# A separate summing loop for the last chunk of two graph layers, with five accumulation banks in turn

## The chip, the cores and the metric

The kernel runs on one core of a Trainium2 chip. The metric is the device time of one execution in microseconds (us), the median of three runs. TensorE is called PE here, VectorE DVE, ScalarE ACT, GpSimd POOL, and SyncE, which issues the direct transfers, SP.

## The reference, cut to what matters

Two graph layers over 12500 nodes and 400000 edges; the edges come sorted by `dst`. The first (L0) is two message passes with sums by `src`, so their messages arrive in no order of the node they are summed into. The second (L1) sums by `dst`.

```python
def _seg_mean(x, idx, n):
    s = jax.ops.segment_sum(x, idx, num_segments=n)
    c = jax.ops.segment_sum(jnp.ones((idx.shape[0],), x.dtype), idx, num_segments=n)
    return s / jnp.maximum(c, 1.0)[:, None]

# L0, first pass ("layer 0" of the kernel)
w = _edge_weights(edge_attr, fc0_w1, fc0_b1, fc0_w2, fc0_b2)
x = node_attr[dst]
msg_s = jnp.einsum('ei,eij->ej', x, wa) * inv
msg_v = jnp.einsum('ei,eij,ec->ejc', x, wb, sh1) * inv
msg = jnp.concatenate([msg_s, msg_v.reshape(E, NV * 3)], axis=-1)
out = _seg_mean(msg, src, N)
...
# L0, second pass ("layer 1" of the kernel)
w = _edge_weights(edge_attr, fc1_w1, fc1_b1, fc1_w2, fc1_b2)
path_a = jnp.einsum('ei,eij->ej', s, wa)
path_b = jnp.einsum('eic,ec,eij->ej', v, sh1, wb) * float(1.0 / np.sqrt(3.0))
node1 = _seg_mean((path_a + path_b) * float(1.0 / np.sqrt(NS + NV)), src, N)
...
# L1 ("layer 2" of the kernel)
msg = jnp.einsum('ei,eio->eo', h_src, W_rel[rel_type]) * e
h_out = jax.ops.segment_sum(msg, dst, num_segments=n_nodes)
```

## The kernel before, in words

Layers 0 and 1 run in `conv_pass`. A *batch* is 640 edges (5 tiles of 128), a *turn* is 5 batches (slots u0 to u4), and there are 125 turns. In each turn the engines compute the messages (the main work), and POOL scatters them into a table in memory (`sorted0`, `sorted1`), in buckets of 256 nodes by `src`. The edges are cut into 5 *chunks* of 25 turns, and each chunk has buckets of its own. A chunk can be summed once all of its messages are scattered, so the sums of a chunk run beside the main work of the next one: the lag is `OFFSET` = 28 turns. The sums of the last chunk (turns 100 to 124 of the sums, batches 500 to 624) have no main work left beside them.

The sums of a turn work on 7 *entries* (a load of 640 rows of the table): `TAKEN = ((0, 1), (2,), (3, 4), (5,), (6,))` says that slots u0 and u2 take two entries each (a *pair*) and u1, u3, u4 one (a *single*). For a batch b:

- SP: `load_sorted` waits until batch b-5 is summed (`block_sums`), reads a row number into a register for each entry, and starts the load into `got`.
- ACT: `relative` computes `code` when the load has landed, `measure` computes `far`, and `find_which` (ACT's part) the last of 5 selection matrices of an entry.
- DVE: `find_which` makes the other 4 selection matrices of each entry (4 TENSOR_SCALAR into `which`). These are called W(b) below, or W(u0) by slot.
- PE: `sum_block` multiplies selection matrices by the loaded rows, 10 matmuls for an entry, into a bank of PSUM. It waits for W(b), for ACT's part, and for the adds of an earlier batch (`block_added`), so that the bank is free.
- DVE: `add_block` adds the bank into `sums`, one TENSOR_TENSOR for an entry, called A(b). Ahead of each it reads a column number into a register; behind the last it waits for its own completion and raises `block_added`.

The order on each engine is written by hand: `pipelined` takes a list of (lag, step), lag in batches, and goes through the five slots of a turn; turns whose steps are all active become a hardware loop, those at the ends are written out. In the sums DVE runs A(b-2), W(b) in layer 0 and A(b-3), W(b) in layer 1. ACT runs `relative`, `measure` of b and then `find_which` of b-1.

PSUM has 8 banks: 5 hold the weight products of the main work (`ps_w`), 1 `ps_in`, and in layer 0 one `ps_rank`. So the sums of layer 0 have one bank, and those of layer 1 two in the order `banks` = 0, 1, 0, 1, 0:

```python
banks = ((0, 0, 0, 0, 0), (0, 1, 0, 1, 0))[layer]
free_since = ((0, 0, 0, 0, 0), (0, 2, 1, 1, 1))[layer]
...
need(pe, block_added, batch - free_since[u])
```

The first line that matters in layer 0: the sum of batch b waits until batch b-1 has been added. After the sums, DVE folds `sums` (L1515 to L1520) and the node stage follows, on which layer 1 or layer 2 waits. Lines of the profile: L1289 the matmuls of the sums, L1492 W, L1502 the adds, L1505 the raising of `block_added`, L1174 the loads, L1368 `code`, L1374 `far`, L1381 ACT's part of `which`.

Of the kernel before, what the change touches and what calls it, by code (L numbers as in the profile page):

```python
# [27 lines left out]
P = 128  # L28
# [36 lines left out]
OFFSET = CT + 3  # L65
SR, SC = 125, E // 125
# [13 lines left out]
main_over = [False]  # L80


def pipelined(eng, steps, turns=TURNS, over=None):

    def turn_of(it, state):
        for u in range(U):
            for (lag, step), active in zip(steps, state):
                turn, slot = it + (u - lag) // U, (u - lag) % U  # L90
                if isinstance(turn, int) and not 0 <= turn < turns:
                    continue
                if active:
                    step(turn, slot)

    def state_of(it):
        first, last = zip(*((it + (0 - lag) // U, it + (U - 1 - lag) // U) for lag, _ in steps))
        if any(f < 1 <= l + 1 or f < turns <= l for f, l in zip(first, last)):
            return None
        if over and turns <= it < over:  # L100
            return None
        return tuple(0 <= f < turns for f in first)

    it, end = 0, turns + max((lag + U - 1) // U for lag, _ in steps)
    while it < end:
        main_over[0] = it >= turns
# [12 lines left out]
def build(nc, x, eaT, he, ev, indices, dst_cols, dst_first, meta, w1, b1, w2, bn0, bn1, ws, wa, basis, comp, out):  # L119
    ctx = ExitStack()  # L120
    with ctx:
# [946 lines left out]
        def conv_pass(layer, semaphores, bucket_sems, sums):  # L1068
# [23 lines left out]
            with ExitStack() as st:  # L1092
# [33 lines left out]
                def _(sp):  # L1126
# [32 lines left out]
                    def load_sorted(turn, u):  # L1159
                        batch = turn * U + u  # L1160
                        if u == 0:
                            if isinstance(turn, int):
                                for k in range(U):
                                    need(sp, scattered[k], 16 * G * min(turn + CT, TURNS))
                                    sp.sem_inc(passed)
                            elif not main_over[0]:
                                for k in range(U):
                                    need(sp, scattered[k], 16 * G * (turn + CT))
                                    sp.sem_inc(passed)
                        need(sp, block_sums, batch - U + 1)  # L1170
                        sp.sem_inc(passed)
                        for v in TAKEN[u]:
                            row = sp.value_load(entry_row[0:1, bass.ds(turn * V + v, 1)], min_val=0, max_val=E - GE)
                            sp.dma_start(got[:, v].rearrange("p g f -> p (g f)"),  # L1174
                                         table[bass.ds(row, GE), :].rearrange("(p g) f -> p (g f)", p=P)).then_inc(sorted_in[v], 16)
                    need(sp, preset, presets)
# [29 lines left out]
                def _(pe):  # L1206
# [71 lines left out]
                    def sum_block(turn, u):  # L1278
                        batch = turn * U + u
# [519 lines left out]
```

## Time and profile before

| what | value |
|---|---|
| time, median of 3 runs (lowest to highest) | 13364.23 us (13362.56 to 13365.14) |
| time of the profiled execution | 13358.99 us |
| its span, first to last instruction | 13357.1 us |
| PE, DVE, ACT, POOL busy | 71%, 81%, 55%, 68% |
| mean granted clock of PE | 0.874 of full speed |

The page cuts the span into 40 slices of 334 us. In the main work of layer 0 (slices 5 to 13) DVE is busy nine tenths, in that of layer 1 (19 to 27) eight. Where the last chunk is summed it is less, and POOL has nothing to do: in slices 14 and 15 (4341 to 5009 us, layer 0, with the node stage behind it) DVE shows 7 and 5 tenths and POOL 3 and 0; in slice 28 (9015 to 9349 us, layer 1) DVE shows 6 and POOL 0. The rows below look into these places. An entry of the timeline shows its start, how long it was busy, engine and line, and in brackets how long the engine had been idle and what ended that.

### The profile page before, as it was taken

What the parts mean: (1) busy time and instruction counts of PE and PEld (TensorE: products, weight loads), DVE (VectorE), ACT (ScalarE), POOL (GpSimd) and SP (SyncE); (2) the same over time, 40 slices, a digit from 0 to 9 for tenths busy, and PEclk for the clock granted to TensorE, in tenths of its full rate; (3) what the DMA queues carried; (4) which work ended last, traced back from release to release, by engine and by line L of the source; (5) the groups of instructions that cost most, each with busy time, mean ns of one, the idle gap of its engine ahead of it and who ended that gap; (6) DMA issues with size and microseconds to landing.
All of it is one profiled execution on the core that took longest, in us unless ns stands there. A gap on an engine that the chain in (4) does not pass through costs nothing. (4 is left out here: it accounts for less than half of the span.)

```text
span 13357.1 us, 333458 instructions
## 1 busy us (share of the span) xinstructions
PE 9529.8 (71%) x70993; PEld 5667.3 (42%) x70994; DVE 10800.3 (81%) x24073; ACT 7405.4 (55%) x20881; POOL 9048.4 (68%) x9389
## 2 busy tenths in 40 slices
PE   2888888888888526667777776762777777777776
PEld 2545555555555424444444444442233333333332
DVE  7788999999999757678888888886677777777776
ACT  0666777777777634446666666665333333333332
POOL 0677777777777307777777777770777777777775
PEclk8999999999999758888888888885888888888887
DMA  1333444444444213334343333331222222222221
GB/s 72 91 87 96 109 107 108 108 108 108 108 108 108 74 56 64 61 67 76 75 76 75 76 75 76 75 66 40 41 40 41 40 40 40 40 40 40 40 40 30
DMA packets 1487783, 942.28 MB, mean 71 GB/s; under 512 B 780995, under 2 KB 1395115, under 8 KB 1486267
## 3 DMA queue, kind: packets, MB, share of 16 engines
q1 hardware_dynamic: 1187672, 796.44, 26.2%
q0 software_dynamic: 300000, 144.60, 6.2%
q8 instruction: 41, 0.67, 0.0%
q14 instruction: 70, 0.57, 0.0%
HBM read 729.67 MB, written 210.18 MB: 70 GB/s over the span
## 5 line engine op out<-in xcount | busy, mean ns | idle before, releaser
L767 POOL DMA_INDIRECT rows_2w<-x_tab,idx_2w x3125 | 2955.9, 946 | 1321.3 <-issue 952.0
L1197 POOL DMA_INDIRECT sorted<-payload_0w,dest_0w x3125 | 3054.3, 977 | 1123.3 <-issue 1022.1
L1197 POOL DMA_INDIRECT sorted<-payload_1w,dest_1w x3125 | 3015.0, 965 | 991.5 <-issue 903.6
L816 PE MATMUL ps_w_2w<-rel_parts,onehot_2w 128*128 128x272 bf16 x9375 | 1917.3, 322 | 1004.8 <-DVE prod_2w L1011 936.5
L1242 PE MATMUL ps_w_1w<-w_sb,hid_1w 128*128 128x320 f32 x6250 | 2335.5, 531 | 30.6 <-DVE prod_1w L1430 29.5
L1242 PE MATMUL ps_w_0w<-w_sb,hid_0w 128*128 128x320 f32 x6250 | 2012.4, 453 | 339.9 <-DVE prod_0w L1430 277.6
L877 ACT ACTIVATE in_window_2w<-distance_2w,ones 128x640 f32<-128x640 f32 x625 | 517.4, 828 | 2323.8 <-PE ps_sum_2w L832 2323.7
L1242 PEld LDWEIGHTS ps_w_1w<-w_sb,hid_1w 128*128 128x128 f32 x6250 | 1390.2, 233 | 641.6 <-issue 314.0
L816 PEld LDWEIGHTS ps_w_2w<-rel_parts,onehot_2w 128*128 128x128 bf16 x9375 | 724.0, 105 | 1899.9 <-DVE prod_2w L1011 1082.7
L1011 DVE TENSOR_TENSOR prod_2w<-ps_w_2w,rows_2w 128x544 f32<-128x544 f32 x1250 | 1030.9, 862 | 588.1 <-DMA rows_2w<-x_tab,idx_2w 575.6
L832 PE MATMUL ps_sum_2w<-in_window_2w,msg_2w 128*32 128x128 f32 x6250 | 1433.1, 316 | 4.9 <-DVE msg_2w L1047 4.9
L1430 DVE TENSOR_TENSOR prod_1w<-ps_w_1w,rows_1w 128x640 f32<-128x640 f32 x1250 | 1230.1, 984 | 250.8 <-PE ps_w_1w L1242 246.2
L1242 PEld LDWEIGHTS ps_w_0w<-w_sb,hid_0w 128*128 128x128 f32 x6250 | 1089.7, 190 | 753.4 <-DVE prod_0w L1430 438.5
L1430 DVE TENSOR_TENSOR prod_0w<-ps_w_0w,rows_0w 128x640 f32<-128x640 f32 x1250 | 1232.4, 986 | 28.7 <-PE ps_w_0w L1242 19.1
L1447 DVE TENSOR_REDUCE msg_1w<-prod_1w 128x80 f32<-128x1600 f32 x625 | 1135.0, 1816 | 7.3 <-issue 0.3
L1447 DVE TENSOR_REDUCE msg_0w<-prod_0w 128x100 f32<-128x1600 f32 x625 | 1130.8, 1809 | 0.0
L872 ACT ACTIVATE distance_2w<-places,from_first_2w 128x128 f32<-128x128 f32 x3125 | 981.2, 389 | 110.9 <-DVEq L930 30.0
L1229 PE MATMUL ps_in_1w<-window_1w,reads_1w 128*128 128x32 bf16 x9375 | 341.3, 179 | 977.6 <-ACT reads_1w L1309 960.5
L1028 DVE TENSOR_REDUCE msg_2w<-prod_2w 128x85 f32<-128x1360 f32 x625 | 974.6, 1559 | 0.0
L1213 PE MATMUL ps_in_0w<-feat_0w,w_sb 128*96 128x320 f32 x2500 | 887.3, 437 | 109.2 <-ACT rows_0w L1332 95.7
L1289 PE MATMUL ps_block_0w<-got_0w,which_0w 128*128 128x85 bf16 x8750 | 502.3, 219 | 503.6 <-DVEq L1505 498.8
L1319 ACT ACTIVATE hid_0w<-ps_in_0w,b_sb 96x320 f32<-96x320 f32 x1250 | 651.1, 521 | 376.3 <-PE ps_in_0w L1213 306.0
(305 smaller groups left out, 15202.7 us busy)
## 6 DMA issues: line engine op xcount, KB each, us to landing
got_0w<-sorted SPq DMA_DIRECT2D x875, 120.0 KB
targets_0w<-short SPq DMA_DIRECT2D x625, 160.0 KB
targets_1w<-short SPq DMA_DIRECT2D x625, 160.0 KB
types_2w<-short SPq DMA_DIRECT2D x625, 160.0 KB
feat_0w<-eaT SPq DMA_DIRECT2D x625, 120.0 KB
hidden<-hid_0w SPq DMA_DIRECT2D x625, 120.0 KB
hid_1w<-hidden SPq DMA_DIRECT2D x625, 120.0 KB
got_1w<-sorted SPq DMA_DIRECT2D x875, 65.0 KB
```

Of the source, the lines that this page charges most:

```text
L767: nc.gpsimd.indirect_dma_start(out=rows[:, u, g, :], out_offset=None, in_=table, in_offset=bass.IndirectOffsetOnAxis(ap=idx[:, u, frm, g:g ...
L816: mm = nc.tensor.matmul(ps_w[:, g, 0:wcols], onehot[:, u, g * P:(g + 1) * P], rel_parts[:, k, :], start=k == 0, stop=k == 2)
L832: mm = nc.tensor.matmul(ps_sum[0:fw, u % 3, 0:P], msg[:, u, g, start:start + fw], in_window[:, u, g, :], start=g == 0, stop=g == G - 1)
L872: ins = nc.scalar.activation(distance[:, g * P:(g + 1) * P], places[:], ACT.Abs, bias=from_first[:, bass.ds(n * G + g, 1)], scale=-1.0)
L1011: nc.vector.tensor_tensor(prod[:, RING[u], g0:g1, :].rearrange("p g (j i) -> p g j i", i=ni), ps_w[:, g0:g1, 0:wcols].rearrange("p g (j i) ...
L1028: nc.vector.reduce_sum(msg[:, u, :, 0:nj], prod[:, RING[u]].rearrange("p g (j i) -> p g j i", i=ni), AX.X).then_inc(msg_ready if layer == ...
L1197: nc.gpsimd.indirect_dma_start(out=table, out_offset=bass.IndirectOffsetOnAxis(ap=dest[:, u, g:g + 1], axis=0), in_=payload[:, u, g, :], i ...
L1213: nc.tensor.matmul(ps_in[0:DH, 0:GE // 2], w1_sb[:], feat[:, u, c * (GE // 2):(c + 1) * (GE // 2)], start=True, stop=True).then_inc(hid_mm, 1)
L1242: mm = nc.tensor.matmul(ps_w[:, g, 0:W], hid[:, u, g * P:(g + 1) * P], w2_sb[:, layer, :], start=True, stop=True)
L1319: nc.scalar.activation(hid[0:DH, u, c * (GE // 2):(c + 1) * (GE // 2)], ps_in[0:DH, 0:GE // 2], ACT.Relu, bias=b1_sb[:]).then_inc(hid_read ...
L1430: nc.vector.tensor_tensor(prod[:, RING[u], g0:g1, :].rearrange("p g (j i) -> p g j i", i=ni), ps_w[:, g0:g1, 0:W].rearrange("p g (j i) -> ...
L1447: nc.vector.reduce_sum(msg[:, u, :, 0:nj], prod[:, RING[u]].rearrange("p g (j i) -> p g j i", i=ni), AX.X).then_inc(msg_ready if layer == ...
```

## The change

The sums of the last chunk of layers 0 and 1 become a second call of `pipelined` on each engine, which starts when the first call is over. `BESIDE` = 100 is the first turn of it. Its lags are its own: DVE runs W(b) and then A(b-2), in both layers; ACT runs `find_which` of b-1, then `relative` and `measure` of b. Its sums go into the five banks of `ps_w`, one for each slot, so that the sum of batch b waits for the adds of batch b-5. Ahead of its second call PE waits for the last multiplication that reads `ps_w`, and SP for all scatters (as the load of turn 100 did before). `pipelined` itself takes a first turn and a last turn for each step.

```diff
+BESIDE = TURNS - CT
...
-def pipelined(eng, steps, turns=TURNS, over=None):
+def pipelined(eng, steps, first=0, turns=TURNS):
+    steps = [(lag, step, ends[0] if ends else turns) for lag, step, *ends in steps]
...
-                    def load_sorted(turn, u):
+                    def load_sorted(turn, u, late=False):
                         batch = turn * U + u
-                        if u == 0:
-                            if isinstance(turn, int):
-                                for k in range(U):
-                                    need(sp, scattered[k], 16 * G * min(turn + CT, TURNS))
-                                    sp.sem_inc(passed)
-                            elif not main_over[0]:
-                                for k in range(U):
-                                    need(sp, scattered[k], 16 * G * (turn + CT))
-                                    sp.sem_inc(passed)
+                        if u == 0 and not late:
+                            for k in range(U):
+                                need(sp, scattered[k], 16 * G * (turn + CT))
+                                sp.sem_inc(passed)
                         need(sp, block_sums, batch - U + 1)
...
-                              + [(OFFSET * U + 4, load_sorted)],
-                              over=OFFSET + TURNS - CT + 1)
+                              + [(OFFSET * U + 4, load_sorted, BESIDE)])
+                    for k in range(U):
+                        sp.wait_ge(scattered[k], 16 * G * TURNS)
+                    pipelined(sp, [(0, load_late)], first=BESIDE)
...
+                    def sum_late(turn, u):
+                        need(pe, block_added, turn * U + u - U + 1)
+                        sum_into(ps_w[:, u], turn, u)
...
+                    pe.wait_ge(mult_done, 2 * NG)
+                    pipelined(pe, [(0, sum_late)], first=BESIDE)
...
+                    pipelined(act, [(1, find_which), (0, relative), (0, measure)], first=BESIDE)
...
+                    def add_late(turn, u):
+                        add_from(ps_w[:, u], turn, u)
...
+                    pipelined(dve, [(0, find_which), (2, add_late)], first=BESIDE)
```

In the rows below, `which_0w` is the tile of selection matrices (W), `sums_0w` the running sums (A, the add), `got_0w` the loaded rows, `ps_block_0w` the one bank of the sums before, and `ps_w_0w` the five banks of the weight products.

On PE, at the top of the loop that sums the last chunk of layer 0, before the change:

```order
L77 ISA [waits block_added_s0]
L77 ISA [waits sorted_in0_s0]
L1289 MATMUL ps_block_0w<-got_0w,which_0w 128x85 [waits which_ready_s0,which_act_s0]
L1289 MATMUL ps_block_0w<-got_0w,which_0w 128x85 x9
L77 REGISTER_ALU [waits sorted_in1_s0]
L1289 MATMUL ps_block_0w<-got_0w,which_0w 128x85 [waits which_ready_s0,which_act_s0]
```

and in the second loop now:

```order
L78 ISA [waits block_added_s0]
L78 ISA [waits sorted_in0_s0]
L1292 MATMUL ps_w_0w<-got_0w,which_0w 128x85 [waits which_ready_s0,which_act_s0]
L1292 MATMUL ps_w_0w<-got_0w,which_0w 128x85 x9
L78 REGISTER_ALU [waits sorted_in1_s0]
L1292 MATMUL ps_w_0w<-got_0w,which_0w 128x85 [waits which_ready_s0,which_act_s0]
```

The matmuls and the places of the waits are the same. What moved is the bank, and the value of `block_added` that is waited for: four batches less.

On DVE, in layer 0, the end of a turn of the loop before (the add of u3, then the pair W(u0) of the next turn, then the branch):

```order
L1502 TENSOR_TENSOR sums_0w<-ps_block_0w,sums_0w 128x2x85
L77 ISA x2
L1492 TENSOR_SCALAR which_0w<-span,code_0w 128x256 x4
L77 REGISTER_ALU
L1492 TENSOR_SCALAR which_0w<-span,code_0w 128x256 x4
L114 REGISTER_ALU
```

and the end of a turn of the second loop now (W(u4), then the two adds of u2, then the branch):

```order
L1498 TENSOR_SCALAR which_0w<-span,code_0w 128x256 x4
L78 REGISTER_ALU
L1511 ISA
L1511 TENSOR_LOAD entry_col
L1511 ISA x2
L1514 ISA
L1514 TENSOR_TENSOR sums_0w<-ps_w_0w,sums_0w 128x2x85
L1511 ISA
L1511 TENSOR_LOAD entry_col
L1511 ISA x2
L1514 ISA
L1514 TENSOR_TENSOR sums_0w<-ps_w_0w,sums_0w 128x2x85
```

The branch stood between W and an add, and stands now behind an add whose completion DVE waits for.

On DVE, in layer 0, the handover from the first call to the second (the adds of batches 498 and 499, then W of 500, 501 and 502, five entries, then the adds of 500):

```order
L1511 TENSOR_LOAD entry_col
L1511 ISA x2
L1514 ISA
L1514 TENSOR_TENSOR sums_0w<-ps_block_0w,sums_0w 128x2x85
L1511 TENSOR_LOAD entry_col
L1511 ISA x2
L1514 ISA
L1514 TENSOR_TENSOR sums_0w<-ps_block_0w,sums_0w 128x2x85
L1498 TENSOR_SCALAR which_0w<-span,code_0w 128x256 x20
```

Before, W(500) stood between the two adds; now nothing does, and three batches of W follow without an add.

## Rows read from the trace of the kernel before

**Rows 1.** Busy time while the last chunk is summed, in layer 0 and in layer 1

```profile
core 0: us, PE busy (x) PEld busy (x) DVE busy (x) ACT busy (x) POOL busy (x), PEclk, DMA share, GB/s
4542.00:4922.00 380.00, 145.28 (x1750) 124.35 (x1750) 205.97 (x869) 195.44 (x511) 0.00 (x0) 0.50 0.20 55
9009.00:9295.00 286.00, 85.83 (x1750) 75.42 (x1750) 188.63 (x862) 187.35 (x510) 0.00 (x0) 0.50 0.16 39
```

**Rows 2.** Waits in the last chunk of layer 0, 4542 to 4922: total, times, longest

```profile
PE ps_block_0w L1289 <- DVEq L1505: 234.2, 125, 2.4
DVE sums_0w L1502 <- PE ps_block_0w L1289: 106.1, 76, 2.0
```

**Rows 3.** Timeline of layer 0: one turn of the last chunk

```profile
4707.21 1.66 DVE L1492 TENSOR_SCALAR which_0w<-span,code_0w 128x256 bf16<-128x256 bf16 x8 [0.34 <-ACT code_0w L1368]
4709.67 1.59 PE L1289 MATMUL ps_block_0w<-got_0w,which_0w 128*128 128x85 bf16 x20 [1.63 <-DVEq L1505]
4712.14 0.34 DVE L1502 TENSOR_TENSOR sums_0w<-ps_block_0w,sums_0w 128x170 f32 x1 [1.65 <-PE ps_block_0w L1289]
4713.00 0.34 DVE L1502 TENSOR_TENSOR sums_0w<-ps_block_0w,sums_0w 128x170 f32 x1 [0.53 <-DVE sums_0w L1502]
4713.63 0.88 PE L1289 MATMUL ps_block_0w<-got_0w,which_0w 128*128 128x85 bf16 x10 [2.37 <-DVEq L1505]
4713.64 1.66 DVE L1492 TENSOR_SCALAR which_0w<-span,code_0w 128x256 bf16<-128x256 bf16 x8 [0.31 <-DVE sums_0w L1502]
...
4716.01 1.59 PE L1289 MATMUL ps_block_0w<-got_0w,which_0w 128*128 128x85 bf16 x20 [1.50 <-DVEq L1505]
```

**Rows 4.** Timeline of layer 1: one turn of the last chunk on DVE, and PE

```profile
9112.83 0.26 DVE L1502 TENSOR_TENSOR sums_1w<-ps_block_1w,sums_1w 128x96 f32 x1 [0.62 <-issue]
9113.43 1.66 DVE L1492 TENSOR_SCALAR which_1w<-span,code_1w 128x256 bf16<-128x256 bf16 x8 [0.34 <-DVE sums_1w L1502]
9115.31 0.26 DVE L1502 TENSOR_TENSOR sums_1w<-ps_block_1w,sums_1w 128x96 f32 x1 [0.22 <-issue]
...
9120.77 1.66 DVE L1492 TENSOR_SCALAR which_1w<-span,code_1w 128x256 bf16<-128x256 bf16 x8 [0.34 <-ACT code_1w L1368]
9122.34 0.25 DVE L1502 TENSOR_TENSOR sums_1w<-ps_block_1w,sums_1w 128x96 f32 x1
9122.90 0.88 DVE L1492 TENSOR_SCALAR which_1w<-span,code_1w 128x256 bf16<-128x256 bf16 x4 [0.31 <-DVE sums_1w L1502]
9124.39 0.26 DVE L1502 TENSOR_TENSOR sums_1w<-ps_block_1w,sums_1w 128x96 f32 x1 [0.61 <-issue]
...
9113.48 1.36 PE L1289 MATMUL ps_block_1w<-got_1w,which_1w 128*128 128x48 bf16 x30 [3.78 <-DVEq L1505]
9116.73 0.96 PE L1289 MATMUL ps_block_1w<-got_1w,which_1w 128*128 128x48 bf16 x20 [1.90 <-DVEq L1505]
```

**Rows 5.** Timeline of layer 1: W(u1), A(u4) of the last turn, written out

```profile
9285.03 0.87 DVE L1492 TENSOR_SCALAR which_1w<-span,code_1w 128x256 bf16<-128x256 bf16 x4 [0.31 <-DVE sums_1w L1502]
...
9286.09 0.26 DVE L1502 TENSOR_TENSOR sums_1w<-ps_block_1w,sums_1w 128x96 f32 x1 [0.18 <-issue]
```

**Rows 6.** A load of u2: the sum that frees it, its start, ACT behind it

```profile
4700.84 1.59 PE L1289 MATMUL ps_block_0w<-got_0w,which_0w 128*128 128x85 bf16 x20 [1.51 <-DVEq L1505]
...
L1174 SPq DMA_DIRECT2D got_0w<-sorted x1: 338/338/338, 4703.4 to 4703.4; - x1
...
4706.71 0.30 ACT L1368 ACTIVATE code_0w<-got_0w,entry_code 128x5 f32<-128x5 f32 x1 [0.87 <-DMA got_0w<-sorted]
```

**Rows 7.** Timeline of DVE: A(499) of layer 0, last add of layer 0, of layer 1

```profile
4541.85 0.34 DVE L1502 TENSOR_TENSOR sums_0w<-ps_block_0w,sums_0w 128x170 f32 x1
...
4921.17 0.34 DVE L1502 TENSOR_TENSOR sums_0w<-ps_block_0w,sums_0w 128x170 f32 x1 [1.96 <-PE ps_block_0w L1289]
...
9295.07 0.26 DVE L1502 TENSOR_TENSOR sums_1w<-ps_block_1w,sums_1w 128x96 f32 x1 [0.90 <-DVE sums_1w L1502]
```

More of the change, by code:

```diff
@@ L77, in need @@
     eng.wait_ge(sem, value)
-main_over = [False]
-def pipelined(eng, steps, turns=TURNS, over=None):
+def pipelined(eng, steps, first=0, turns=TURNS):
+    steps = [(lag, step, ends[0] if ends else turns) for lag, step, *ends in steps]
     def turn_of(it, state):
         for u in range(U):
-            for (lag, step), active in zip(steps, state):
+            for (lag, step, last), active in zip(steps, state):
                 turn, slot = it + (u - lag) // U, (u - lag) % U
-                if isinstance(turn, int) and not 0 <= turn < turns:
+                if isinstance(turn, int) and not first <= turn < last:
                     continue
@@ L96, in state_of @@
     def state_of(it):
-        first, last = zip(*((it + (0 - lag) // U, it + (U - 1 - lag) // U) for lag, _ in steps))
-        if any(f < 1 <= l + 1 or f < turns <= l for f, l in zip(first, last)):
-            return None
[L100 to L104, printed above, removed]
+        spans = [(it + (0 - lag) // U, it + (U - 1 - lag) // U, last) for lag, _, last in steps]
+        if any(f < max(first, 1) <= l + 1 or f < last <= l for f, l, last in spans):
+            return None
+        return tuple(first <= f < last for f, _, last in spans)
+    it, end = first, max(last + (lag + U - 1) // U for lag, _, last in steps)
     while it < end:
-        main_over[0] = it >= turns
         state, stop = state_of(it), it + 1
@@ L1278, in sum_block, with sum_into @@
                     def sum_block(turn, u):
-                        batch = turn * U + u
-                        need(pe, block_added, batch - free_since[u])
+                        need(pe, block_added, turn * U + u - free_since[u])
+                        sum_into(ps_block[:, banks[u]], turn, u)
+                    def sum_late(turn, u):
+                        need(pe, block_added, turn * U + u - U + 1)
+                        sum_into(ps_w[:, u], turn, u)
+                    def sum_into(bank, turn, u):
                         for v in TAKEN[u]:
@@ L1288, in sum_block @@
                                 for g in range(G):
-                                    mm = nc.tensor.matmul(ps_block[:, banks[u], at:at + ncols], which[:, v, g, h * P:(h + 1) * P],
+                                    mm = nc.tensor.matmul(bank[:, at:at + ncols], which[:, v, g, h * P:(h + 1) * P],
                                                           got_parts[:, v, g, 0:ncols], start=g == 0, stop=g == G - 1)
@@ L1495, in add_block, with add_from @@
                     def add_block(turn, u):
+                        add_from(ps_block[:, banks[u]], turn, u)
+                    def add_late(turn, u):
+                        add_from(ps_w[:, u], turn, u)
+                    def add_from(bank, turn, u):
                         need(dve, block_sums, turn * U + u + 1)
```

22 lines of the change are left out of this document (12 added, 10 removed).

## The prediction

> **What bounds the kernel now.** I read the busy shares of the span first, to find where no engine is full, then the windows over those places, then the waits in them, and last the timeline of one turn. The change touches only the sums of the last chunk, so the question is what sets the pace of a turn there.
>
> The windows [rows 1] hold 1750 matmuls each. A turn has 7 entries of 10 matmuls, so both are the 25 turns of the last chunk: 380 us in layer 0 and 286 us in layer 1, or 15.2 and 11.4 us a turn. In layer 0 no engine is near full: DVE 54% (205.97 of 380), ACT 51%, PE 38%, transfers 20%. In layer 1 DVE has 66%. POOL has nothing to do in either. The two together are 666 of 13357 us, 5%, and that is all the change can work on.
>
> Layer 0 is a chain through one bank. PE waits 234 us of the 380 for the raising of `block_added`, 125 times, once for each batch; DVE in turn waits 106 us for PE [rows 2]. In the timeline [rows 3]: the sum of u0 starts at 4709.67 and is busy 1.59; its first add starts at 4712.14, 0.88 us after; the second 0.86 later, at 4713.00; the sum of u1 starts at 4713.63, 0.29 after that add ends. A pair costs 3.96 us so. A single costs 2.38 (4713.63 to 4716.01). Twice 3.96 and three times 2.38 are 15.06, and the row of the window has 15.2: nothing else sets this turn. W(u2), which DVE starts at 4713.64, is hidden beside the sum.
>
> Layer 1 has two banks, and there DVE sets the turn although it shows 66%. In its rows [rows 4] no wait for PE stands before an add; the gaps are "issue" or DVE's own completion: 0.60 us from the start of an add to the start of the next W (9112.83 to 9113.43), 0.56 in the case at 9122.34. One turn is 11.56 us (9112.83 to 9124.39). Two things in it are not DVE's own. The first add of u0 starts at 9115.31, 1.88 us after the pair W started, while another pair W has its add after 1.57 (9120.77 to 9122.34). The sum of u0 could only start when A(u4) was done, at 9113.48; a pair of this layer takes 0.96 on PE (the row at 9116.73), and with the 0.88 from the end of a sum to its add this gives 9115.32. So 0.31 us a turn is still the bank. And W(u1) to A(u4) takes 1.49 (9122.90 to 9124.39) where the loop's branch stands between them, but 1.06 where the same two are written out without a branch [rows 5]: the branch costs 0.43.
>
> **The change part by part.** The same 175 entries of each layer are loaded, selected, multiplied and added; no instruction of any cost is added. What changes is what each waits for.
>
> *The ring of five.* The sum of b waits for the adds of b-5 instead of b-1 in layer 0. DVE runs W(b), A(b-2), so A(b-3) is done when W(b) is, and PE never waits for a bank. What is late next? Three candidates.
>
> DVE. Its turn is that of layer 1 without the 0.31: 11.25 us. Adds are longer in layer 0: 0.34 against 0.26, which shows only where DVE waits for the completion, in add to W: 0.64 (4713.00 to 4713.64) against 0.56 to 0.60, so 5 x 0.06 = 0.3. Add to add is the same, 0.86 here. This gives 11.55 us a turn in layer 0. Bounds: if a pair W holds its add back 1.88 rather than 1.57 and the branch costs twice as much behind an add, 11.55 + 0.62 + 0.43 = 12.6, not seen together in any row, so I end at 12.3; if the branch hides altogether, 11.1. I take 11.55, since every piece of it stands in a row of the saturated turn.
>
> The round trip of a load. A batch's rows are loaded once batch b-5 is summed. From the end of the sum at 4702.43 the load starts at 4703.4, and ACT takes the second entry of the pair at 4706.71 [rows 6]: 4.28 us. With the sum (1.59), ACT's `code` (0.30), the pair W (1.66) and 0.3 for the handing over I get 8.1 us around the ring of five batches, against 11.55: 3.4 us of slack. ACT's long waits for transfers are this slack, and cost nothing.
>
> ACT. It did the same 175 entries in 286 us in layer 1, busy 187 of them [rows 1], that is 7.5 us a turn. ACT's new order (its `which` of b-1 before it waits for the load of b) can only bring the sum forward. PE has 5.8 us a turn (145.28/25) at the granted clock of 0.50, the lower level; it could do twice the work and not be the bound, so a change of the clock would change nothing.
>
> *The sum lies early enough for its add.* In the tightest place A(u0) follows W(u2). Between the end of W(u0) and that add lie A(u3), W(u1), A(u4) and W(u2): 0.56 + 1.06 + 0.60 + 1.57 = 3.8 us, and the sum needs 0.2 + 1.59 + 0.88 = 2.7.
>
> *The handover in layer 0.* Before, W(500) ran beside the sum of 499. Now A(499) must be done first. A(499) starts at 4541.85 [rows 7], as it hangs on PE's chain, which is the same up to there; W(500) starts 0.65 later, at 4542.5. The end: 24 turns of 11.55 are 277.2; the last turn has no branch, and behind its last pair of adds A(623) and A(624) follow 0.86 apart and 0.34 long: 11.55 - 0.43 - 0.64 + 0.86 + 0.86 + 0.34 = 12.5. The last add then ends at 4542.5 + 277.2 + 12.5 = 4832.2 instead of 4921.17 + 0.34 = 4921.5. Layer 0 gains **89 us**. Each 0.1 us a turn is 2.4 us: 12.3 gives 71, 11.1 gives 100.
>
> *Layer 1.* The 0.31 goes; the branch moves from W-to-add to add-to-W and I leave it at 0.43. 24 x 0.31 = 7.4. At the handover A(498) and A(499) stand in a row (0.86 each) instead of between two W (1.06 + 0.56 - 0.87 = 0.75 each), about 0.5 lost at both ends together. Layer 1 gains **7 us**. Bounds: with the branch free 24 x 0.43 = 10 more, 17; with it doubled and W-to-add at its worst 24 x 0.3 the other way and nothing gained, -6.
>
> *SP's waits on the scatters and PE's wait on the last multiplication* stand at conditions that are met by then: turn 100's load waited for the same scatters before, and the last multiplication is two turns of sums earlier. Cost 0; if the loads started late the price would be at most one round trip, 4.3 us in each layer.
>
> The node stage follows the last add in the same way, and the last chunk lies on the path in both layers (all engines are below 70% there and the next layer needs its result), so the gain is kept in full. The profiled execution took 13358.99 us: 13358.99 - 89 - 7 = 13263. It lies 5.2 below the median of the runs, 13364.2, so the median to come is **13268 us**.
>
> **A rule beside the branch.** The rows give 0.43 us for the branch at the loop's end [rows 4, 5]. The Trainium skill, "Advanced Engine Details and Errata", section "Control Flow Timing", has about 108 ns for a compare-and-branch. By that figure a turn would be 0.32 shorter in layer 0 and in layer 1, an estimate of some 15 us less in all, 13253. The rows say that the turn's end costs more than the branch alone, and I stay with them; a cheaper turn's end is the first of the rivals.
>
> **The rivals.**
>
> *The branch hides (7%).* The turn's end now lies behind a wait of DVE, and register work may be cheaper there. For it: pair W hides all that stands behind it (1.57 is less than its own 1.66). Against: behind an add nothing runs that could hide it. Layer 0 gains 100, layer 1 gains 17: 13247.
>
> *Adds beside sums are slow, or the sum comes late (7%).* In the last chunk no add ever ran while PE wrote another bank, as PE always waited. If this holds each add or each sum back so that a turn of layer 0 takes 13.3 us, layer 0 gains 89 - 24 x 1.75 = 47 and layer 1 nothing: 13317. Against: a pair has 1.1 us of slack, singles more.
>
> *The round trip of the loads takes the place of the bank (4%), slower.* Its place is SP's wait for the sum of b-5. It sets the turn from a round of 11.55 us, and makes the kernel slower from 15.2 us in layer 0, with layer 1 then also over its 11.4: the 4.28 of rows 6 would have to become more than 11.4. Were it 12, the turns would be 15.8 in both: 24 x 0.6 + 24 x 4.4 = 120 us more, 13484. Against it: transfers are busy a fifth, and at the new pace would be a little over a quarter.
>
> *The change doesn't do what it says (3%).* The wait is put down to `block_added`, but were it ACT's part of `which`, which comes after the wait for the next load, five banks would help little: within 15 of 13364. Against: each sum starts 0.29 to 0.4 after an add ends.
>
> **How the numbers follow.** The forecast has 79%: 13268, its own range 13246 (both low bounds) to 13300 (12.3 us a turn in layer 0, -6 in layer 1). The first rival lies inside it. To leave out no more than 2 in 10 I go a little further up toward the second: 13246 to 13306. A measurement of this kernel can tell 0.2% (27 us) from no change. Faster by more than that: forecast and the first two rivals, 93%. Within it: 3%. Slower: 4%.
>
> **What would show it right or wrong.** In the changed profile: the 1750 matmuls of the last chunk of layer 0 in about 290 us, DVE at 70% there and ACT at 67%; in layer 1 about 280 us. PE's waits in layer 0 are for W, hardly for `block_added`. No add waits for PE in the loop. Pair W to add 1.6 in both layers. Add to W about 1.0 where the branch is, 0.6 elsewhere. ACT still waits for transfers, less. It would be wrong if adds wait for PE, if W waits for `code` behind a transfer, or if the main loops take another time, which I leave out of the sum.

## The result, and the profile after

The changed kernel takes 13240.5 us (median of 4 runs, 13237.6 to 13241.9), the kernel before beside it 13364.6 (4 runs): a ratio of 0.9907, 95% interval 0.989 to 0.9924. It is 124 us faster. The prediction was 13268, 27 us above, and its range ended at 13246, 5.5 us above the time. The profiled execution took 13241.2 us, its span is 13239.4.

To see where the 124 us come from I mark three moments in each profile: the start of the last scatter on POOL in a layer, the start of the fold on DVE that follows the last add (the first `tensor_tensor` on `flat`), and the end of the span. Between scatter and fold lies what I call the tail.

| us | before | after | difference |
|---|---|---|---|
| to the last scatter of layer 0 | 4504.6 | 4507.4 | +2.8 |
| tail of layer 0 | 417.1 | 313.5 | -103.6 |
| fold of layer 0 to last scatter of layer 1 | 4073.5 | 4079.1 | +5.6 |
| tail of layer 1 | 300.3 | 276.2 | -24.1 |
| fold of layer 1 to the end | 4061.6 | 4063.2 | +1.6 |

All of the gain is in the two tails; the median moved by 124 us, the two profiled executions by 118. The busy time of the same work, which [rows 1] showed for before, is now (start and end, length, busy us of PE, PE's weight loads, DVE, ACT and POOL, granted clock, share and rate of transfers):

```profile
4543.00:4821.00 278.00, 147.80 (x1750) 123.18 (x1750) 202.61 (x876) 191.75 (x509) 0.00 (x0) 0.51 0.28 75
8906.00:9176.00 270.00, 97.52 (x1750) 79.35 (x1750) 189.24 (x876) 197.53 (x524) 0.00 (x0) 0.50 0.18 43
```

The same 1750 matmuls take 278 us instead of 380 in layer 0 and 270 instead of 286 in layer 1. The busy time of the engines is nearly as it was; DVE comes to 73% and 70%, and the clock is at its lower level (0.50) as before. The waits of layer 0 in that stretch answer to [rows 2] (us in total, times, longest):

```profile
PE ps_w_0w L1292 <- DVE which_0w L1498: 127.0, 121, 2.4
ACT code_0w L1373 <- DMA got_0w<-sorted: 60.2, 65, 2.4
DVE which_0w L1498 <- DVE sums_0w L1514: 29.6, 86, 0.6
```

PE waits for the selections W, and for no bank: the 234 us for `block_added` are gone. No add waits for PE: the 106 us of [rows 2] are gone too. What DVE still waits for is almost only itself. One turn of layer 0 on DVE (start, duration, line, what, and in brackets the idle time ahead of it), where [rows 3] had PE and DVE taking turns:

```profile
4563.31 1.66 DVE L1498 TENSOR_SCALAR which_0w<-span,code_0w 128x256 bf16<-128x256 bf16 x8 [0.64 <-DVE sums_0w L1514]
4564.88 0.33 DVE L1514 TENSOR_TENSOR sums_0w<-ps_w_0w,sums_0w 128x170 f32 x1
4565.52 0.88 DVE L1498 TENSOR_SCALAR which_0w<-span,code_0w 128x256 bf16<-128x256 bf16 x4 [0.31 <-DVE sums_0w L1514]
4566.56 0.34 DVE L1514 TENSOR_TENSOR sums_0w<-ps_w_0w,sums_0w 128x170 f32 x1 [0.16 <-issue]
4567.20 1.66 DVE L1498 TENSOR_SCALAR which_0w<-span,code_0w 128x256 bf16<-128x256 bf16 x8 [0.31 <-DVE sums_0w L1514]
4568.78 0.33 DVE L1514 TENSOR_TENSOR sums_0w<-ps_w_0w,sums_0w 128x170 f32 x1
4569.31 0.34 DVE L1514 TENSOR_TENSOR sums_0w<-ps_w_0w,sums_0w 128x170 f32 x1 [0.20 <-DVE sums_0w L1514]
...
4572.61 0.33 DVE L1514 TENSOR_TENSOR sums_0w<-ps_w_0w,sums_0w 128x170 f32 x1 [0.17 <-issue]
4573.46 0.34 DVE L1514 TENSOR_TENSOR sums_0w<-ps_w_0w,sums_0w 128x170 f32 x1 [0.51 <-DVE sums_0w L1514]
4574.42 0.68 DVE L1498 TENSOR_SCALAR which_0w<-span,code_0w 128x256 bf16<-128x256 bf16 x3 [0.62 <-DVE sums_0w L1514]
```

The reader is to see three distances between starts. From W(u2) at 4567.20 the two adds of u0 follow at 4568.78 and 4569.31: 0.53 apart. The two adds of u2, at 4572.61 and 4573.46 behind the single W(u4), are 0.85 apart. The turn's end, from that last add to the next W(u0), is 0.96 against 0.64 elsewhere (4564.88 to 4565.52). The turn is 11.11 us here, as nearly all of them are; the one before it took 11.16 (W(u0) at 4552.15 and 4563.31). The forecast had 11.55.

The same turn in layer 1, of which [rows 4] showed the kernel before:

```profile
9152.41 1.66 DVE L1498 TENSOR_SCALAR which_1w<-span,code_1w 128x256 bf16<-128x256 bf16 x8 [0.61 <-ACT code_1w L1373]
...
9156.16 1.66 DVE L1498 TENSOR_SCALAR which_1w<-span,code_1w 128x256 bf16<-128x256 bf16 x8 [0.31 <-PE ps_w_1w L1292]
9157.73 0.25 DVE L1514 TENSOR_TENSOR sums_1w<-ps_w_1w,sums_1w 128x96 f32 x1
9158.27 0.26 DVE L1514 TENSOR_TENSOR sums_1w<-ps_w_1w,sums_1w 128x96 f32 x1 [0.28 <-DVE sums_1w L1514]
...
9162.27 0.26 DVE L1514 TENSOR_TENSOR sums_1w<-ps_w_1w,sums_1w 128x96 f32 x1 [0.59 <-DVE sums_1w L1514]
9163.14 1.07 DVE L1498 TENSOR_SCALAR which_1w<-span,code_1w 128x256 bf16<-128x256 bf16 x5 [0.61 <-ACT code_1w L1373]
```

It takes 10.73 us (9152.41 to 9163.14) where 11.25 was forecast, with the same two short distances: 0.54 from add to add of u0, 0.87 at the turn's end.

The handover and the end in layer 0, beside [rows 7]:

```profile
4542.45 0.34 DVE L1514 TENSOR_TENSOR sums_0w<-ps_block_0w,sums_0w 128x170 f32 x1 [1.95 <-PE ps_block_0w L1292]
4543.01 4.01 DVE L1498 TENSOR_SCALAR which_0w<-span,code_0w 128x256 bf16<-128x256 bf16 x20 [0.23 <-DVE sums_0w L1514]
...
4552.15 1.66 DVE L1498 TENSOR_SCALAR which_0w<-span,code_0w 128x256 bf16<-128x256 bf16 x8 [0.43 <-ACT code_0w L1373]
...
4820.42 0.34 DVE L1514 TENSOR_TENSOR sums_0w<-ps_w_0w,sums_0w 128x170 f32 x1 [0.89 <-DVE sums_0w L1514]
```

A(499) starts at 4542.45 and W(500) 0.56 later. W(500), W(501) and W(502) run as one row of 20 selections, since the first two have no add behind them. So the first turn takes 9.14 us (4543.01 to 4552.15), not a whole turn.

### The profile page after: what moved, and what is told of

Read it like the earlier page. It is cut to its first block and busy times, and to the rows that moved or that the text cites. A ratio compares the mean times of both kernels' runs of the same rounds, so it can differ in the third digit from the quotient of the medians.

```text
span 13239.4 us, 333234 instructions
## 1 busy us (share of the span) xinstructions
PE 9612.3 (73%) x70993; PEld 5705.1 (43%) x70994; DVE 10780.1 (81%) x24073; ACT 7408.2 (56%) x20881; POOL 9065.0 (68%) x9389
## 5 line engine op out<-in xcount | busy, mean ns | idle before, releaser
L1239 PE MATMUL ps_w_1w<-w_sb,hid_1w 128*128 128x320 f32 x6250 | 2373.4, 538 | 30.3 <-DVE prod_1w L1436 29.8
L829 PEld LDWEIGHTS ps_sum_2w<-in_window_2w,msg_2w 128*32 128x32 f32 x6250 | 466.9, 116 | 888.0 <-issue 881.3
```

The costliest lines, as they stand in the source:

```text
L829: mm = nc.tensor.matmul(ps_sum[0:fw, u % 3, 0:P], msg[:, u, g, start:start + fw], in_window[:, u, g, :], start=g == 0, stop=g == G - 1)
L1239: mm = nc.tensor.matmul(ps_w[:, g, 0:W], hid[:, u, g * P:(g + 1) * P], w2_sb[:, layer, :], start=True, stop=True)
```

## The experiments

Eight kernels ran, four on one chip and four on another, each set beside its own runs of the kernel before. All times are medians; "after" is the changed kernel, 13240.5.

| kernel | us | before beside it | ratio, 95% interval |
|---|---|---|---|
| old banks | 13359.1 | 13362.7 | 0.9998 (0.9988 to 1.0007) |
| old order | 13262.9 | 13362.7 | 0.9925 (0.9908 to 0.9941) |
| both columns read first | 13275.7 | 13362.7 | 0.9934 (0.9917 to 0.9951) |
| no wait for the own add | 13013.7 | 13362.7 | 0.9738 (0.9722 to 0.9755) |
| turns written out | 13184.3 | 13365.1 | 0.9863 (0.9847 to 0.988) |
| one selection less | 13216.2 | 13365.1 | 0.9886 (0.9869 to 0.9902) |
| before, no wait for the own add | 13179.6 | 13365.1 | 0.986 (0.9843 to 0.9876) |
| no wait, written out | 12973.1 | 13365.1 | 0.9707 (0.9691 to 0.9724) |

**Old banks: is it the ring?** The new loops and their order stay, only the banks are those of before:

```
     def sum_late(turn, u):
-        need(pe, block_added, turn * U + u - U + 1)
-        sum_into(ps_w[:, u], turn, u)
+        need(pe, block_added, turn * U + u - free_since[u])
+        sum_into(ps_block[:, banks[u]], turn, u)
     def add_late(turn, u):
-        add_from(ps_w[:, u], turn, u)
+        add_from(ps_block[:, banks[u]], turn, u)
```

> The changed kernel, but its second loops sum into the banks of before (one in layer 0, two in layer 1) and PE waits for the adds as before. Theory (the ring of five gives the gain; DVE's own pieces set the turn once it is there): a turn of the last chunk of layer 0 goes from 11.16 us back to 15.1, 24 x 3.95 = 95 us; in layer 1 the first add of u0 waits again for its bank, 0.3 a turn, 7 us. Time near 13342 (13330 to 13350). Rival (the new lags and the loop of its own carry a good part): the turn of layer 0 stays under 14 us, time under 13315.

Measured: 13359.1. The new loops and order alone gain nothing that can be told from zero; without the ring there is no gain. The timeline of layer 0, DVE and PE (PE's weight loads and other engines left out):

```profile
4706.50 0.33 DVE L1514 TENSOR_TENSOR sums_0w<-ps_block_0w,sums_0w 128x170 f32 x1
...
4707.13 0.88 PE L1292 MATMUL ps_block_0w<-got_0w,which_0w 128*128 128x85 bf16 x10 [1.64 <-DVEq L1517]
...
4708.88 0.33 DVE L1514 TENSOR_TENSOR sums_0w<-ps_block_0w,sums_0w 128x170 f32 x1 [0.87 <-PE ps_block_0w L1292]
```

The chain is back: add at 4706.50, sum at 4707.13, next add at 4708.88, a single's 2.38 as in [rows 3]. In layer 1 (turn 11.37, start to start of W(u0), 9061.93 to 9073.30) the same order of instructions gives

```profile
9065.67 1.66 DVE L1498 TENSOR_SCALAR which_1w<-span,code_1w 128x256 bf16<-128x256 bf16 x8 [0.31 <-DVE sums_1w L1514]
9067.58 0.26 DVE L1514 TENSOR_TENSOR sums_1w<-ps_block_1w,sums_1w 128x96 f32 x1 [0.25 <-issue]
9068.44 0.26 DVE L1514 TENSOR_TENSOR sums_1w<-ps_block_1w,sums_1w 128x96 f32 x1 [0.60 <-DVE sums_1w L1514]
```

From the pair W to the add of u0 it is 1.91, and 0.86 from that add to the next; the forecast took the second for DVE's own pace. With five banks the same two distances are 1.57 and 0.54. So the bank cost layer 1 0.66 us a turn in two places, 0.34 ahead of the first add, which was seen, and 0.32 ahead of the second, which the row puts down to DVE's own completion. The records of DVE's sequencer, which runs the register instructions, show how. These are the two reads of a column for u0 (nanoseconds; start of the first and of the second), both in layer 1, with the old banks and in the changed kernel:

```profile
L1511 DVEq TENSOR_LOAD <-entry_col x2: 302/308/314, 9066.8 to 9067.7; - x2
L1511 DVEq TENSOR_LOAD <-entry_col x2: 304/304/305, 9156.7 to 9157.5; - x2
```

In both the second read starts 0.8 to 0.9 us after the first. With the old banks the first stands behind the wait for the sum and starts 1.1 after W (9065.67), so that the second starts behind the start of the first add (9067.58). In the changed kernel the first starts 0.5 after W (9156.16), and the second starts before the first add does (9157.73), while DVE still makes selections.

**Old order: what did the other lags do?** The lags in the new loops are those of the old ones:

```
-pipelined(dve, [(0, find_which), (2, add_late)], first=BESIDE)
+pipelined(dve, [((2, 3)[layer], add_late), (0, find_which)], first=BESIDE)
-pipelined(act, [(1, find_which), (0, relative), (0, measure)], first=BESIDE)
+pipelined(act, [(0, relative), (0, measure), (1, find_which)], first=BESIDE)
```

> The changed kernel, but in the second loops DVE and ACT keep the order and the lags of before (DVE adds b-2, in layer 1 b-3, and then selects b; ACT takes relative, measure, then its part of which). Theory: the same instructions in the same circle, only the branch stands elsewhere: within 12 us of the changed kernel's 13240, turns of 10.8 to 11.4 us in both layers. Rival: the new order is worth the 28 us by which the forecast fell short, time 13265 or more.

Measured: 13262.9, 22 us slower than after, which I had not expected. It is all in layer 0 (tail 337.6 against 313.5; the turn is 12.05; in layer 1 it is 10.77, 0.05 from that of the new order):

```profile
4708.30 1.66 DVE L1498 TENSOR_SCALAR which_0w<-span,code_0w 128x256 bf16<-128x256 bf16 x8 [0.34 <-PE ps_w_0w L1292]
...
4709.32 1.66 PE L1292 MATMUL ps_w_0w<-got_0w,which_0w 128*128 128x85 bf16 x20 [1.17 <-DVE which_0w L1498]
...
4711.84 0.34 DVE L1514 TENSOR_TENSOR sums_0w<-ps_w_0w,sums_0w 128x170 f32 x1 [0.46 <-issue]
```

With A(b-2) ahead of W(b) only one W lies between a pair's own W and its add. The sum of the pair starts 1.02 behind its W, takes 1.66, and 0.86 later, at 4711.84, its add starts: DVE is back in a chain with PE. The pair of u2 shows the same (its sum ends at 4716.01, its add starts at 4716.88). So it happens twice a turn: from the single W ahead of such an add to the add it is 1.33 and 1.34, where a single W and its add were 1.04 apart. The second add of u0 now stands behind that single W too, and add to add is 0.85 instead of 0.53. The three come to 0.91 of the 0.94 us by which the turn is longer. ACT's order was changed in the same run, but PE waits in this tail for DVE's part of `which` alone (151 us, 123 times), and not for ACT's. So with the ring the lag is worth 22 us, and without the ring (old banks) nothing: the two parts of the change do not add up.

**Both columns read first: are the two adds of a pair held apart by the read of their column?** DVE reads a bucket's column (`value_load`) ahead of each add. Here both are read ahead of the first add:

```
+cols = [dve.value_load(entry_col[0:1, bass.ds(turn * V + v, 1)], ...) for v in TAKEN[u]]
-for v in TAKEN[u]:
-    col = dve.value_load(entry_col[0:1, bass.ds(turn * V + v, 1)], ...)
+for v, col in zip(TAKEN[u], cols):
```

> The changed kernel, but DVE reads the column numbers of a pair both ahead of its first add, in all loops. Theory (what the forecast missed is that behind a pair W the second register read is hidden, 0.54 from add to add instead of 0.86, and that the read is the whole of the difference): now the pair of u2 has 0.54 too, 0.3 us less in each of 50 turns of the last chunks, 15 us; in the main loops up to 0.2 for each of 400 pairs where DVE is the bound, 0 to 60 us. Time 13165 to 13228. Rival (the 0.54 comes from the length of W by itself, not from the read): add to add of u2 stays at 0.86, time 13240.

Measured: 13275.7, 35 us slower. The expectation fell, but the rows show the read itself:

```profile
4703.60 0.87 DVE L1498 TENSOR_SCALAR which_0w<-span,code_0w 128x256 bf16<-128x256 bf16 x4 [0.24 <-DVE sums_0w L1514]
4705.36 0.82 DVE L1514 TENSOR_TENSOR sums_0w<-ps_w_0w,sums_0w 128x170 f32 x2 [0.89 <-issue]
```

Behind a single W the first add now starts 1.76 after the W instead of 1.04, and the second 0.48 after the first (busy 0.82 for the two, 0.34 of it the last). So a read with the register operations around it costs 0.7 us when nothing hides it; the read itself is 0.30 us long (the TENSOR_LOAD above). It is only moved, and where it now stands nothing else can run; where it was, it ran beside the first add. Behind the pair W two reads are too much as well: the first add of u0 stands 1.97 behind W(u2) (4710.68 to 4712.65), not 1.58. The turn is 0.69 longer in layer 0 (11.80) and 0.54 in layer 1 (11.26), which over their turns is most of the 35 us.

**One selection less: is DVE's work the bound, or what its sequencer does?** In the last chunk's loops DVE runs a copy of `find_which` that leaves the selection for g = 0 out:

```
-for g in on_dve:
+for g in range(1, G - 1):
```

> In the last chunk's loops VectorE leaves out the selection for g = 0 of every entry, so part of the sums of the last 25 turns is computed from a stale selection matrix; all waits stay. Theory (VectorE is the bound in the new loops): seven selections of about 0.21 us go from each turn, 1.45 us, so turns of 9.7 (layer 0) and 9.3 (layer 1), 24 turns each: about 70 us less, 13,170 (13,155 to 13,190). Rival 1: the chain from sum to add, or ScalarE at 71% of the stretch, is nearly as late; then less than 30 us go and the time is over 13,210. Rival 2: a shorter run of selections no longer hides the two reads of the bank column, and some 0.3 us come back per pair: turn about 10.3, 13,195 to 13,210.

Measured: 13216.2, 24 us less, not 70. A turn of layer 0 is 10.6 us (10.58 here):

```profile
4574.84 1.26 DVE L1506 TENSOR_SCALAR which_0w<-span,code_0w 128x256 bf16<-128x256 bf16 x6 [0.62 <-ACT code_0w L1373]
...
4576.71 0.68 DVE L1506 TENSOR_SCALAR which_0w<-span,code_0w 128x256 bf16<-128x256 bf16 x3 [0.31 <-DVE sums_0w L1522]
4577.72 0.34 DVE L1522 TENSOR_TENSOR sums_0w<-ps_w_0w,sums_0w 128x170 f32 x1 [0.34 <-issue]
4578.37 1.27 DVE L1506 TENSOR_SCALAR which_0w<-span,code_0w 128x256 bf16<-128x256 bf16 x6 [0.31 <-ACT code_0w L1373]
4579.55 0.33 DVE L1522 TENSOR_TENSOR sums_0w<-ps_w_0w,sums_0w 128x170 f32 x1
4580.40 0.33 DVE L1522 TENSOR_TENSOR sums_0w<-ps_w_0w,sums_0w 128x170 f32 x1 [0.51 <-DVE sums_0w L1522]
...
4585.42 1.27 DVE L1506 TENSOR_SCALAR which_0w<-span,code_0w 128x256 bf16<-128x256 bf16 x6 [0.61 <-ACT code_0w L1373]
```

A single W of three starts its add 1.01 later (4576.71 to 4577.72); one of four took 1.04. A pair W of six has its second add 2.03 later (4578.37 to 4580.40); one of eight took 2.11. Taking 0.2 us of work away per entry changed neither by more than 0.08: both distances are set by the reads, one read for the first, two for the second. Only the first add behind a pair W moved, by 0.3 to 0.4, and add to add of u0 went back from 0.53 to 0.85. The 24 us lie in the range of the first rival, but neither PE nor ScalarE is the cause: no wait of DVE for `code` is longer than the 0.31 and 0.61 it also waits for itself. The mechanism of the second rival is the one in the rows, larger than I had priced it.

**Turns written out: what do the loop and its indices cost?**

```
-if state is None or stop - it < 3:
+if first or state is None or stop - it < 3:
```

This writes out every turn of the new loops; only they have a `first` above 0.

> All turns of the last chunk's loops are written out, with no branch and with indices as constants; every instruction and wait is the changed kernel's. Theory (the loop costs a branch and register arithmetic, as the written-out first turns suggest: 10.46 us a turn in layer 1 against 10.72 in the loop): the add-to-selection step at a turn's end, 0.95 us in the layer 0 loop, comes to the 0.64 of the other slots, and the turn of 11.16 comes to 10.3 to 10.8; over 24 turns of each layer 10 to 30 us together, so 13,210 to 13,230. Rival 1: the branch hides behind the adds and nothing is gained, 13,235 to 13,245. Rival 2: longer code has to be fetched and the engines wait for it, slower than 13,245.

Measured: 13184.3, 56 us less than after, below the range of the theory. The turn is 9.87 in layer 0 (4561.98 to 4571.85, the second row below being the start of the next turn):

```profile
4561.98 1.66 DVE L1498 TENSOR_SCALAR which_0w<-span,code_0w 128x256 bf16<-128x256 bf16 x8 [0.22 <-DVE sums_0w L1514]
...
4571.85 1.66 DVE L1498 TENSOR_SCALAR which_0w<-span,code_0w 128x256 bf16<-128x256 bf16 x8 [0.22 <-DVE sums_0w L1514]
4573.42 0.33 DVE L1514 TENSOR_TENSOR sums_0w<-ps_w_0w,sums_0w 128x170 f32 x1
4573.97 0.87 DVE L1498 TENSOR_SCALAR which_0w<-span,code_0w 128x256 bf16<-128x256 bf16 x4 [0.22 <-DVE sums_0w L1514]
4574.86 0.34 DVE L1514 TENSOR_TENSOR sums_0w<-ps_w_0w,sums_0w 128x170 f32 x1
```

Against the loop's turn: from add to W 0.55 in all five places (3.45 us in sum become 2.75), from a single W to its add 0.88 in three places (1.04 before). That is 0.70 + 0.48 = 1.18 of the 1.24 us. The turn's end alone is 0.41 of it. The rest is what the indices cost in every slot: the sequencer no longer works out the index of a read or a wait in registers ahead of it. The read itself is as long as before (0.30 us). Some turns take 10.1 us here, as DVE waits 0.57 for `code` in them: ACT is close behind.

**No wait for the own add.** After the adds of a batch DVE waits until its last add is done, to raise `block_added` for PE. Here it doesn't, and PE waits for the count of added entries, which each add raises itself:

```
-need(dve, entries_added, turn * V + TAKEN[u][-1] + 1)
-dve.sem_inc(block_added)
...
-need(pe, block_added, turn * U + u - U + 1)
+need(pe, entries_added, added_before(turn, u, U - 1))
```

and the same in the main loops, with their number of banks. `added_before` counts the entries of the batches up to that one.

> The changed kernel, but PE waits for the count of added entries, which each add raises itself, in place of the count of batches, so that DVE no longer waits for its own completion behind the adds of a batch, in all loops. Theory (DVE sets the turn, and each wait for its own completion is paid in full): from add to the next W 0.3 instead of 0.6 us, five times a turn, 1.3 us a turn, 50 turns: 65 us in the last chunks; in the main loops 0.2 for each of 1000 batches where DVE is the bound, up to 200 us. Time 13000 to 13180. Rival (another engine or the load's round trip stands close behind DVE): the turn stays within 0.4 us of 11.16, time 13220 or more.

Measured: 13013.7, 227 us less than after: 126 in layer 0's main part (last scatter at 4381.4), 64 in its tail (249.6) and 38 from there to the fold of layer 1. In the tail:

```profile
4502.47 0.33 DVE L1517 TENSOR_TENSOR sums_0w<-ps_w_0w,sums_0w 128x170 f32 x1
4502.72 0.86 DVE L1501 TENSOR_SCALAR which_0w<-span,code_0w 128x256 bf16<-128x256 bf16 x4
...
4509.37 0.34 DVE L1517 TENSOR_TENSOR sums_0w<-ps_w_0w,sums_0w 128x170 f32 x1 [0.51 <-DVE sums_0w L1517]
4510.00 1.66 DVE L1501 TENSOR_SCALAR which_0w<-span,code_0w 128x256 bf16<-128x256 bf16 x8 [0.29 <-ACT code_0w L1376]
```

From add to W it is 0.25 instead of 0.64, and 0.63 instead of 0.96 at the turn's end; the turn is 9.10 us (4500.90 to 4510.00), others up to 9.3. The 38 us of layer 1 are all in its tail; its main part took 4079.5, as before the edit (4079.1). The windows, one in layer 0's main part and one in the tail:

```profile
2000.00:3000.00 1000.00, 874.33 (x7233) 583.18 (x7231) 971.27 (x2330) 813.75 (x2366) 763.09 (x778) 1.00 0.44 113
4420.00:4620.00 200.00, 127.51 (x1537) 110.49 (x1535) 168.35 (x763) 169.72 (x458) 0.00 (x0) 0.50 0.35 94
```

DVE is busy 97% in the main part, where it is at 95% in the changed kernel, and does 5% more instructions (2330 against 2225) in the same 1000 us. In the tail DVE and ACT are both near 85%.

**The same without the ring.** The kernel before, with only that wait taken out in the same way:

> The kernel before, with only VectorE's wait for its own last add taken out (TensorE waits for the count of added entries). Theory (the wait costs VectorE some 0.35 us at each batch wherever VectorE sets the pace, and is part of the round from sum to add to the next sum where the bank is waited for): layer 0's main part 123 us shorter as with the ring, the tails 5 times 0.35 us a turn shorter, 44 us in layer 0 and 10 to 40 in layer 1, so 13,155 to 13,190. Rival 1: in the tails the event of the last add itself is what TensorE waits for, so they do not move, and only the main part gains: 13,240. Rival 2: the main part's gain needs the new loops, and the time stays above 13,300.

Measured: 13179.6, inside the range, but made up otherwise than I wrote: layer 0's main part 125 us (last scatter at 4379.7), its tail only 20 (397.2 against 417.1), not 44, and layer 1 38. In the tail of layer 0:

```profile
4571.00 0.34 DVE L1505 TENSOR_TENSOR sums_0w<-ps_block_0w,sums_0w 128x170 f32 x1 [0.65 <-DVE sums_0w L1505]
4571.25 1.65 DVE L1495 TENSOR_SCALAR which_0w<-span,code_0w 128x256 bf16<-128x256 bf16 x8
...
4586.00 0.34 DVE L1505 TENSOR_TENSOR sums_0w<-ps_block_0w,sums_0w 128x170 f32 x1 [0.65 <-DVE sums_0w L1505]
```

DVE goes on 0.25 after its add, but the turn is still 15.00 us (15.15 before): one bank between PE and DVE sets it, as the first rival had it. So the ring gains 166 us on top of that edit (13179.6 to 13013.7) and 124 where the wait stays: once the chain through the bank is gone, the wait is on the path.

**Both together.** The kernel without the wait and with the turns written out:

> The changed kernel without VectorE's wait for its own last add (TensorE waits for the count of added entries instead), and with the last chunk's turns written out. Theory (without the wait ScalarE and VectorE are both near 85% of the stretch, and what is left is a chain through both): the written-out turns give little more, 0 to 15 us below the 13,014 of the loop without the wait: 13,000 to 13,014. Rival (the branch and the registers are on the path of both engines): 9.2 us a turn come to 8.6, some 30 us less, 12,985.

Measured: 12973.1, 41 us below the loop without the wait, more than the rival's 30. It is the fastest version, 2.9% below the kernel before. In its tail of layer 0 DVE and ACT are both over 90%:

```profile
4420.00:4520.00 100.00, 68.66 (x850) 59.01 (x848) 90.93 (x424) 92.44 (x254) 0.00 (x0) 0.53 0.41 106
```

I had taken the 85% of both as a limit of a chain between them; at least a part of it was the loop.

## Why the prediction was wrong, by its own steps

The profiled sum had 96 us of gain by the last adds, and 118 came. Layer 0 gave 101 instead of 89, since the fold stands at 4820.9 and not behind 4832.2; layer 1 gave 18.5 instead of 7 (9295.5 - 9176.2, less layer 0's 100.8); the rest lost 1.6. The other 6 us of the 28 are the step from a profile to the median.

- **The ring of five, what bound layer 0 and what is late next: right.** PE's 234 us for `block_added` and the adds' 106 us for PE are gone, and DVE sets the pace. The run with the old banks gives back all of it (fold of layer 0 at 4922.7, before 4921.7).
- **DVE's turn, 11.55 us: the step that failed.** It came to 11.11. A distance was carried over from rows 3 and 4 that was not DVE's own. "Add to add is the same, 0.86 here" holds behind a single W, but behind the pair W it became 0.53 in layer 0 and 0.54 in layer 1. The second read of a column stood, in the kernel before, behind a wait of the first add for its sum, and began only then; with the sum there in time it runs ahead beside eight selections. The old-banks run shows the 0.86 coming back with the bank and nothing else changed, and the records of the two reads show that it is the second read that starts late. In layer 1 I had seen the bank in the 1.88 and missed that it was also in the 0.87 behind it: 0.32 us a turn, 8 us in each layer.
- **The branch, 0.43 wherever it stands: too much.** At its new place it costs 0.32 (0.96 against 0.64) in layer 0 and 0.30 (0.87 against 0.57) in layer 1, about 3 us in each layer. The two pieces together, 0.33 and 0.11, are the 0.44 us by which a turn of layer 0 is shorter than forecast (11.11 against 11.55). In layer 1 they are 0.45 of 0.52.
- **The handover: right in where it begins (0.56 behind A(499), forecast 0.65), wrong in its first turn.** I priced 24 turns of the loop and a last one; the first lacks two batches of adds and took 9.14, 2.4 us less. The other 23 turns lost 10.2 (4552.15 to 4807.64). The start 0.5 later (4543.01) and a last turn 0.6 longer than priced (13.1) go against these, which leaves about the 11.4 us that layer 0 ended earlier than forecast. In layer 1, 23 turns of 0.52 are 12.0, about the 11.5 missed; smaller pieces of both signs, a first turn of 9.4 and a main part 5.6 longer among them, I have not accounted for one by one.
- **Layer 1's 0.31 a turn for the bank: right** (1.57 instead of 1.88 from the pair W to its add), but half of what the bank cost.
- **The round trip of a load: right in that it isn't the bound.** ACT still waits 60 us for transfers in layer 0. Turns of 9.10 us, and of 7.9 to 9.5 with both edits, were reached with the same ring of loads, so the slack against 11.55 was real, and the 8.1 us were not too low by much.
- **The sum lies early enough for its add: right, and worth more than the text said.** No add waits for PE. The old order shows that without this slack layer 0 has turns of 12.05: 22 us that the prediction had neither as a gain of the new lags nor as a risk.
- **SP's and PE's added waits at no cost, and main loops unchanged: right in layer 0, open in layer 1.** The 2.8 us more of layer 0 say nothing, as two runs with the same main loops (old order, old banks) have its last scatter at 4504.5 and 4505.0. From the fold to the last scatter of layer 1 it took 4073.5 before and 4077 to 4085 in all other versions, the kernel before without the wait included, so a cost of a few us is not ruled out.
- **From the profile to the median, 5.2 us up: wrong.** It was a property of that one execution. The profiled execution of the changed kernel lies 0.7 above its median. Without this term forecast and range would have lain 5 us lower, the end of the range just above the time.
- **The rivals.** The branch doesn't hide, but the time lies below even the 13247 of that rival, because the largest of the missed pieces was none of the rivals. That its 100 and 17 us for the two layers are near the 101 and 18.5 measured is chance. Adds beside sums are not slow, no round trip took the bank's place, and the change does what it says.

The rule named beside the branch, the Trainium skill, "Advanced Engine Details and Errata", "Control Flow Timing", has about 108 ns for a compare-and-branch. The measured extra of the turn's end, 0.30 to 0.32 us, is three times that, as more than a branch stands there: the sequencer's records at 4573.9 to 4574.2 show a register operation, the branch, itself 0.06 us long with 0.2 from its start to the next record, and another register operation. The estimate of 13253 was nearer to the time than mine for another reason: only 0.11 of the 0.44 us a turn in layer 0, and 0.13 of the 0.52 in layer 1, were the turn's end.

## What to carry to other kernels

A distance between two instructions of one engine that is taken over to a changed kernel has to be freed first of the wait that the change removes, also where the row says that the engine waited only for itself. The sequencer's own records show where it stood. An engine at 70% whose gaps are small waits and reads of its own is full: price the gaps one by one, and look for the cheapest way to be rid of them (here a wait for the own add that another counter made needless, and a short loop written out) before work is taken away. A lag and a ring of buffers are to be tried together: here the ring with the old lags was worth 100 us, the new lags without the ring nothing, and both 124.

## What the runs showed of the hardware that I had not expected

- **A register read on DVE costs 0.7 us in the open, with the register operations around it.** Moved ahead of the first add behind a single W, it held it back from 1.04 to 1.76. It ran beside work that was already queued (the second read of u0 at 9157.5 beside the selections, add to add 0.54), but not past the wait for the sum (old banks, 0.86). The Trainium skill, "DMA: Bandwidth & Descriptors", "Latency and other measured facts", has a floor of about 600 ns for a `tensor_load`. The record of the read is shorter here, 0.30 us in the median of 1750 (0.297 to 0.356); only with what stands around it does it come to 0.7.
- **A wait for the engine's own last instruction, with the raising of a semaphore behind it, costs 0.3 to 0.4 us each time where DVE sets the pace** (add to W 0.64 with it, 0.25 without), and taking both out at 625 batches in each layer gained 227 us beside the ring. A counter that the add raises itself serves the other engine as well.
- **Less work made the gaps longer.** With a quarter of a W gone, 1.4 us a turn, only 0.5 of it came out in layer 0 (11.11 to 10.6), since the selections had been the cover of the reads.
- **25 turns written out gained 56 us in two loops** and no fetch of the longer code is to be seen in the timeline: the gaps from add to W are 0.22 and alike from slot to slot, but for the 0.57 for `code` in some turns.
